# Down projection: the last 64 rows of h of two groups as one 128-row operand

## The diff under test

The sixth matmul of a tile takes all 128 rows of `hq5`, the 64-row chunks of both groups of a pair. Its weights are a new tile `wd5` with one plane for even and one for odd groups; in each plane the half that belongs to the other group is zero. `hq5` is clipped once a pair, with the even group, and has two buffers. GpSimd fills `wd5` with zeros at the start, and ScalarE copies the two halves of the weights into it after the last copy of turned weights.

```diff
+        wd5 = sb("wd5", [P, 2, C], BF16)
...
-        hq5 = sb("hq5", [P, GT], BF16)
+        hq5 = [sb(f"hq5{k}", [P, GT], BF16) for k in range(2)]
...
-        NINIT = 9
+        NINIT = 10
...
+            eng.wait_ge(s["act_misc"], 2)
             for g in range(NG):
-                rows = slice(LASTM * (g % 2), LASTM * (g % 2) + LASTM)
...
-                        mm = eng.matmul(to, hq5[rows, tok], wdT[rows, 5, :], start=False, stop=True)
+                        mm = eng.matmul(to, hq5[g // 2 % 2][:, tok], wd5[:, g % 2, :], start=False, stop=True)
...
                 for piece in range(2, 6):
                     copy_weights(piece)
+                eng.wait_ge(s["act_wT"], 6)
+                eng.wait_ge(s["pool_init"], NINIT)
+                eng.copy(wd5[0:LASTM, 0, :], wdT[0:LASTM, 5, :])
+                eng.copy(wd5[LASTM:, 1, :], wdT[LASTM:, 5, :]).then_inc(s["act_misc"], 1)
...
-                     (vaug[1][:, :, :], 1.0), (round_sb[:, 0:1], ROUND), (round_sb[:, 1:2], 0.0), (HMAX[:, :, :], 0.0),
+                     (vaug[1][:, :, :], 1.0), (round_sb[:, 0:1], ROUND), (round_sb[:, 1:2], 0.0), (HMAX[:, :, :], 0.0), (wd5[:, :, :], 0.0),
...
             def clip_h(g, tok):
-                rows = slice(LASTM * (g % 2), LASTM * (g % 2) + LASTM)
-                eng.tensor_scalar(hq5[rows, tok], h165[rows, tok], QMAX, -QMAX - 1, ALU.min, ALU.max)
+                if g % 2 == 0:
+                    eng.tensor_scalar(hq5[g // 2 % 2][:, tok], h165[:, tok], QMAX, -QMAX - 1, ALU.min, ALU.max)
                 eng.tensor_scalar(hq[g % 2][:, :, tok], h16[g % 2][:, :, tok], QMAX, -QMAX - 1, ALU.min, ALU.max) \
                    .then_inc(s["dve_hq"], 1)
```

## The computation

```python
def _act_fake_quant(x, clip_factor):
    scale = sigmoid(clip_factor) * max(abs(x)) / 127
    return clip(round(x / scale), -128, 127) * scale

def _weight_fake_quant(w):          # one scale per row
    scale = max(abs(w), axis=1, keepdims=True) / 127
    return clip(round(w / scale), -128, 127) * scale

# x: 32 x 128 x 256, ctx: 32 x 128 x 192, 16 heads, hidden size 704
x = x + xattn(layernorm(x), ctx)
z = layernorm(x)
xq   = _act_fake_quant(z, clip_x)
gate = xq @ _weight_fake_quant(w_gate).T      # 256 -> 704
up   = xq @ _weight_fake_quant(w_up).T
h    = _act_fake_quant(silu(gate) * up, clip_down)
x = x + h @ _weight_fake_quant(w_down).T      # 704 -> 256
```

## Baseline

| | us |
|---|---|
| median of 3 runs | 351.83 |
| lowest and highest | 351.59, 352.89 |
| the profiled execution's own time | 351.5 |
| its span in the trace | 349.7 |
| busy, TensorE matmuls | 326.1 |
| busy, VectorE | 314.8 |
| busy, ScalarE | 276.2 |
| busy, GpSimd | 250.3 |

### Its profile

The page is one execution under the profiler, slowest core; times in us unless marked ns, Lnnn a source line. Parts: engine busy times, 40 slices in busy tenths (PEclk is TensorE's granted clock), DMA queues, the critical chain, the costliest instruction groups (busy, mean ns, idle before and its releaser), DMA issues.

```text
span 349.7 us, 10841 instructions
## 1 busy us (share of the span) xinstructions
PE 326.1 (93%) x3999; PEld 244.1 (70%) x3999; DVE 314.8 (90%) x623; ACT 276.2 (79%) x522; POOL 250.3 (72%) x423
## 2 busy tenths in 40 slices
PE   8789999999999899999999999999969999987995
PEld 5667887877888678888888888886734444443553
DVE  3689999999999999999899999999985999988897
ACT  3388878798888898888888888887828999839980
POOL 4855688998889799898989899966535777541341
PEclk9999999999999999999999999999989999998999
DMA  6545101110101101001111000000000000000535
GB/s 181 153 130 146 31 26 42 41 31 26 30 29 38 43 29 31 29 28 38 47 28 29 28 24 15 14 13 2 2 0 2 1 3 0 0 3 0 176 126 180
DMA packets 19760, 15.71 MB, mean 45 GB/s; under 512 B 2426, under 2 KB 19452, under 8 KB 19708
## 3 DMA queue, kind: packets, MB, share of 16 engines
q1 hardware_dynamic: 18704, 14.16, 13.5%
q10 hardware_dynamic: 1004, 0.86, 0.8%
HBM read 10.82 MB, written 4.19 MB: 43 GB/s over the span
## 4 chain that ended last, share of the span: by engine, by line
PE 57%; DVE 23%; issue 10%; ACT 7%; DMA 1%; DVEq 0%; POOL 0%; ACTq 0%; POOLq 0%
PE ps_g L535 6%; PE ps_s L506 6%; PE ps_g L555 6%; PE ps_g L455 6%; DVE mx L1061 5%; PE ps_s L488 4%; PE ps_g L439 4%; PE ps_g L441 3%; PE ps_g L466 3%; PE ps_g L467 3%; PE ps_g L407 3%; PE ps_g L670 2%; PE ps_g L731 2%; DVE qa L1086 2%; ACT Hb L885 2%
## 5 line engine op out<-in xcount | busy, mean ns | idle before, releaser
L754 ACT ACTIVATE pT<-ps_g 128x512 f32<-128x512 f32 x126 | 65.1, 604 | 22.8 <-PE ps_g L535 22.7
L1061 DVE TENSOR_REDUCE mx<-ps_s 128x16 f32<-128x2048 f32 x32 | 73.3, 2289 | 4.1 <-PE ps_s L506 3.5
L760 ACT ACTIVATE pT<-pT 128x1024 f32<-128x1024 f32 x63 | 67.4, 1070 | 0.0
L952 POOL TENSOR_SCALAR pT<-pT 128x1024 f32<-128x1024 f32 x31 | 32.3, 1041 | 18.0 <-ACT pT L760 16.6
L535 PE MATMUL ps_g<-qa,ka 32*128 32x128 f32 x1024 | 37.6, 282 | 3.1 <-issue 2.3
L535 PEld LDWEIGHTS ps_g<-qa,ka 32*128 32x128 f32 x1024 | 32.2, 186 | 9.0 <-issue 8.9
L506 PE MATMUL ps_s<-km,qT 32*128 32x256 f32 x512 | 34.6, 379 | 3.3 <-ACT xhT L795 2.5
L455 PE MATMUL ps_g<-xhT,wq 128*128 128x128 f32 x256 | 33.9, 275 | 0.6 <-ACT xhT L795 0.6
L555 PE MATMUL ps_g<-pT,vaug 128*32 128x128 f32 x992 | 33.5, 276 | 0.0
L944 POOL TENSOR_TENSOR ka<-km,spare_row 128x512 f32<-128x512 f32 x32 | 33.5, 1046 | 0.0
L488 PE MATMUL ps_s<-wo,attnT 128*128 128x256 f32 x124 | 32.0, 381 | 0.8 <-DVE attnT L1158 0.8
(11 more groups left out here) (179 smaller groups left out, 808.1 us busy)
## 6 DMA issues: line engine op xcount, KB each, us to landing
X<-in_x SPq DMA_DIRECT2D x32, 128.0 KB, 2.3
out<-y SPq DMA_DIRECT2D x15, 256.0 KB, 2.4
ctx<-in_ctxT SPq DMA_DIRECT2D x32, 64.0 KB, 1.8
ctx<-in_ctxT SPq DMA_DIRECT2D x32, 32.0 KB, 2.0
wd_f<-in_w_down SPq DMA_DIRECT2D x1, 704.0 KB, 4.3
wg_f<-in_w_gate SPq DMA_DIRECT2D x1, 640.0 KB, 4.3
wu_f<-in_w_up SPq DMA_DIRECT2D x1, 640.0 KB, 4.5
wq<-in_Wq ACTq DMA_DIRECT2D x1, 256.0 KB, 4.3
```

The costliest lines, as they stand in the source:

```text
L754: eng.activation(pT[b.par][:, w, :], STRIPS[w], ACT.Relu, scale=-1.0).then_inc(s["act_neg"], 1)
L760: eng.activation(tiles, tiles, ACT.Exp, scale=-1.0).then_inc(s["act_exp"], 1)
L1061: eng.tensor_reduce(mx[:, :, :], ps_s[:, :, :].rearrange("p w (j t) -> p w j t", j=4), AX.X, ALU.max).then_inc(s["dve_max"], 1)
```

## Expected

The prediction took VectorE to set the down stage's pace once TensorE is faster; the saved wait and longer adds about cancel, set-up is free, and four clips save 1.16: 351.83 - 1.16, about 350.7 us, range 349.8 to 351.7.

## Measured

Change in run time: -0.64%.

The changed kernel took 349.01 us (median) against 351.83; the ratio is 0.9936, with a 95% interval from 0.9907 to 0.9964. One of the five executions behind the 349.01 took 811.96 us at full granted clock, for a reason that nothing here shows; the ratio goes by the other four, and it is not the quotient of the two medians, which is 0.992. The profiled execution after took 349.01 us, with a span of 347.2 us.

The account below looks back on a forecast made before the run.

Parts of the forecast that it names:

- the freed time of TensorE: Down stage: TensorE falls from 3.44 to about 3.12 us a group, 2.6 us in all, little of it reaching the end.
- Where it was lost: Down stage: VectorE saves its 0.41 us wait but gives back 0.39 as its add meets GpSimd's, about nothing.
- each saved clip is worth the 0.29 us of its row: Down stage, odd groups: VectorE saves four clips of 0.29 us each, 1.16 us, all on its chain.
- the set-up (two copies and a fill) costs nothing: Two ScalarE copies in an idle 5.84 us before the up stage and a GpSimd fill at the start: no cost.
- The range: Whole kernel: a time from 349.8 to 351.7 us around the predicted 350.7 us.
- The sum: Whole kernel: 351.83 us less 1.16 for the saved clips, about 350.7 us.
- The rival at 349.1 us: Down stage: adds stay near 0.77 us without the waits, winning some four times 0.4 us more; held unlikely.

Follow-up runs that it names:

- the larger measurement: The changed kernel unaltered, timed again on more executions against the kernel before: 349.54 us against 350.95, ratio 0.9959 (0.9937 to 0.9981).

## Review

### Why the prediction was wrong in size and right in kind

The main cause: in each odd group VectorE no longer clips the 64-row chunk (the upper 64 partitions of `hq5`), and each of these clips had cost it about 0.4 us. Four of them are the 1.54 us by which the down stage, the last stage of the kernel, became shorter (35.29 to 33.75 us): 0.29 at the first, and 1.23 over the three pairs of groups that follow, 0.41 each. With the clip put back into the changed kernel the stage took 35.37 us. The faster TensorE is the condition for the gain, and nothing of its own: with the sixth matmul on 64 rows again, and the clips still saved, the stage took 35.07 us. The time for two groups, from one clip of `hq` (or what stands ahead of it) to that of the group after next, or by TensorE's tiles where they set the pace:

| kernel | two groups, us | what holds it |
|---|---|---|
| before | 7.11 | VectorE; until 333.88 us it also waits for TensorE (6.92) in each group |
| sixth matmul on 64 rows, clip shared | 6.92 | TensorE, 8 tiles at 0.865 |
| sixth matmul on 128 rows, odd clip put back | 7.10 | VectorE |
| changed | 6.67 | VectorE |
| changed, GpSimd's adds cut to one column | 6.74 | ScalarE, 11 operations |

Where VectorE is named, its add is held by GpSimd's. In the last row two groups take no less, since ScalarE holds them. That down stage was 1.00 us shorter all the same: with short adds its last clip began 24.85 us into the stage instead of 25.34, and from there to the end it took 7.90 us instead of 8.41.

- That the freed time of TensorE would mostly not reach the end: right. The prediction put it at 2.6 us; it was more, 0.21 us a tile or 6.7 us over 32 tiles, since the five neighbours of the 64-row matmul became faster too (0.65 to 0.55 us). With the odd clip put back the kernel took 351.22 us against 351.26, so none of it reached the end.
- Where it was lost: right. The forecast was that VectorE would save its wait of 0.41 us for TensorE and give 0.39 back, because its add would meet GpSimd's add of the same group. The waits went in all groups but the first, and the adds of the six groups between the first and the last took 1.26 to 1.27 us, where the add behind the wait of 0.41 had taken 0.77. Before and after, VectorE's add ended 0.54 to 0.56 us behind GpSimd's, so the wait ahead of it had cost nothing. With GpSimd's adds cut to one column VectorE's took 0.69 us and the down stage 32.75 us, 1.00 less. The Trainium skill, "SBUF — State Buffer", section "SBUF: two separate sides", says that an operation of VectorE with two inputs in SBUF and one of GpSimd that reads SBUF share a port pair as an exclusive lock, so that the later one waits for the other's whole instruction; 1.27 against 0.69 us agrees.
- That each saved clip is worth the 0.29 us of its row: this step failed, and it is the term that was mis-sized. A row's duration is not what the operation takes from its engine. Put back into the changed kernel, a clip over the upper 64 partitions made the down stage longer by 0.41 us, one of the same size over the lower 64 by 0.21: neighbouring operations of VectorE overlapped by 0.07 to 0.08 us, and the one that starts at partition 64 overlapped at neither end. So 4 x 0.29 = 1.16 became 1.54. The Trainium skill, "VectorE: DVE Perf Modes", section "Two Vector instructions with no wait between them", has a rule for this: an instruction is held until all earlier ones of VectorE have finished if an operand of it starts in another group of 32 partitions than in the last instruction that read or wrote the same memory. The two clips here agree.
- That the set-up (two copies and a fill) costs nothing: right within the noise. With the set-up alone the kernel took 351.49 us against 351.26, a ratio of 1.0006 (0.9985 to 1.0027).
- The range: 349.8 to 351.7 us was drawn about the sum and left out how far executions of one kernel lie apart. Those of the kernel before ran from 349.68 to 352.89 us, the longer ones at a lower mean granted clock of TensorE (0.997 and 0.983 at the two ends). The sum started from 351.83, the median of three, where 23 executions gave 350.95; and three of the four executions of the changed kernel at 348.24 to 349.69 us had a clock of 0.995 or more, against three of twelve in the larger measurement, 349.54 us. So of the 2.82 us between the first two medians 1.54 lie in the changed stage; nothing in the runs ties the other 1.28 to the change, and they are put down to the luck of the draw. Both times lie below the range, the second by 0.26 us, which is less than the 0.38 us by which the clips were priced too low.
- The rival at 349.1 us, that the adds stay near 0.77 us without the waits: its time was met and its mechanism was not. The adds took 1.27 us, so 349.01 us near it is chance.

What slows a tile with a 64-row matmul can be read from the weight loads, though no run tests it apart. Of the kernel before (TensorE's weight loads, start us, us):

```profile
325.14 0.44 PEld L731 LDWEIGHTS ps_g<-wdT,hq 128*128 128x128 bf16 x5
325.80 0.09 PEld L732 LDWEIGHTS ps_g<-wdT,hq 64*128 64x128 bf16 x1 [0.21 <-issue]
326.01 0.11 PEld L731 LDWEIGHTS ps_g<-wdT,hq 128*128 128x128 bf16 x2
```

and after:

```profile
324.94 0.54 PEld L734 LDWEIGHTS ps_g<-wdT,hq 128*128 128x128 bf16 x5
325.48 0.10 PEld L735 LDWEIGHTS ps_g<-wd,hq 128*128 128x128 bf16 x1
```

After, a load begins about every 0.1 us with no gap, ahead of its matmul. Before, there is a gap of 0.21 us in front of the 64-row load, and that load and the one behind it begin at the very times at which their matmuls are shown to begin (325.80 and 326.01), so neither seems to be hidden behind a running matmul, at about 0.1 us each, 0.21 in all. With the 64 rows alone put back the tile took 0.87 us again. The Trainium skill, "TensorEngine Tiling (Array Packing)", section "Key Properties", says that changing the tiling mode drains TensorE. The change from 128 to 64 rows and back in each tile, at 0.21 us, fits this, if a single 64-row matmul counts as another mode; the drain itself is not shown here.

### What to carry to other kernels

Price an operation by how much later the next one starts because of it, with the overlaps that it breaks on either side: an operation of VectorE on the upper partitions amid full ones cost 0.41 us where its row said 0.29. Before a wait is counted as a gain, look whether something else holds what comes behind it: VectorE's wait of 0.41 us for TensorE lay beside GpSimd's add and was free. Where two engines run level, an improvement of either alone gains little; here the saved clips alone were worth 0.2 us, the faster matmul alone nothing, and both together 1.5. Before a fraction of a per cent is judged, cut the changed stage out of several profiles and sort the executions by granted clock.

### What the runs showed of the hardware

- A 64-row matmul amid 128-row ones made a tile of six matmuls 0.21 us longer (0.865 against 0.657). Half of that lay in its five neighbours (0.65 against 0.55 us) and half in itself (0.21 against 0.10), so that beside the slowed neighbours, at 0.13 us each, it had looked only 0.08 us longer.
- A clip of VectorE over partitions 64 to 127 between operations that start at partition 0 cost 0.41 us, over partitions 0 to 63 it cost 0.21; both were 0.28 to 0.29 us busy.
- VectorE's add with two inputs in SBUF took 0.69 us alone, and beside GpSimd's it ended 0.54 to 0.56 us behind that one.
- The granted clock at the start of the down stage differs between executions, and a kernel bound by TensorE there is exposed to it: with the set-up alone the stage took 36.74 us with TensorE at 1.2 GHz from 317 to 322 us, against 35.29 with a mean of 0.66. The changed kernel took 33.75 and 33.74 us in two profiles with different clocks there (0.75 and 0.67 from 317 to 322 us).
